# Router scores of a mixture layer from raw rows in groups of four tiles, and its split weights kept for a second layer

## What was changed

Both mixtures: TensorE turns the raw x in groups of four tiles, as each quarter of x arrives. The gate (times gamma, padded to 32 columns) is the loaded operand of the scores, which come out by expert in four groups of 32 partitions and are turned back, eight transposes in all; the mean is taken off afterwards by `mean * sum(gate*gamma)`, and the scale `rstd2` is made by quarter from the variance alone. ScalarE writes the normalised rows and issues their stores.

First mixture: GpSimd makes 9 of the 16 low parts; TensorE makes the other 7 as `ident*w + (-ident)*w_hi` in PSUM and ScalarE copies them out. During its tile loop, SyncE stores the four arrays of parts in 32 pieces of 512 KB, one after every second tile. Second mixture: these are loaded in 16 pieces of 1 MB, and nothing is split. The starting value of the sum (x) is stored after the weights' loads in both.

```diff
...
 LAG = 5
 XG = 3
-XF = 2
 HOT = 2
+GT = 4
+GROUPS = NT // GT
+GE = 32
 HOT_T = 4
 MIDDLE = N // 2 - 1
 ROUND = 6
@@ -97,6 +99,8 @@
         self.sem = sem
...
-            self.xf = [sb(f"xf{i}", [P, 4, C], F32) for i in range(XF)]
-            self.xt4 = [sb(f"xt4_{i}", [P, KC * P], F32) for i in range(4)]
+            self.shared = [sb(f"xt_xf_hot{i}", [P, KC * GT * P], F32) for i in range(HOT)]
+            self.xt4 = [x[:].rearrange("p (k n) -> p k n", k=KC) for x in self.shared]
+            self.by_expert = [sb(f"by_expert{i}", [P, 2 * P], F32) for i in range(2)]
+            self.minus = sb("minus_ident", [P, P], F32R)
+            self.fixed = sb("fixed", [P, 2, E], F32)
+            self.shift = sb("minus_mean_rstd", [P, NT], F32)
...
-    EARLY = (3, 4, 5, 6)
-    BEFORE_X = 6
-
-    def __init__(self, core, mem, tag, sums):
+    BY_POOL = 9
+    EARLY = (2, 3, 4, 5)
+    AHEAD = 3
+    BEFORE_RANKS = 4
+    PARTS = 4 * E
+        self.kept, self.from_kept = kept, from_kept
+        self.parts = [*mem.w1, *mem.w2]
+        self.xf = [*(mem.staged if from_kept else ()), *mem.shared]
...
         sp.wait_ge(c.const, c.CONSTS)
         sp.dma_start(self.xf_d[SPARE:ROWS, :].rearrange("(b p) c -> p b c", p=P),
                      c.zero_row[:].unsqueeze(1).to_broadcast([P, 2, XW])).then_inc(self.comb_stored, 16)
+        sp.dma_start(self.sums[0][SPARE:ROWS, :].rearrange("(b p) c -> p b c", p=P),
+                     c.zero_row[:, 0:C].unsqueeze(1).to_broadcast([P, 2, C])).then_inc(self.sum_started, 16)
+        self.load_weights(sp)
+        sp.wait_ge(self.comb_stored, 32)
         there = self.sums[0][0:N, :].rearrange("(t p) c -> p t c", p=P)
         for q in range(c.QUARTERS):
             cut = slice(q * NT // c.QUARTERS, (q + 1) * NT // c.QUARTERS)
             sp.dma_start(there[:, cut, :], c.x[:, cut, :]).then_inc(self.sum_started, 16)
-        for sum_d in self.sums[1:]:
-            zeros = c.zero_row[:, 0:C].unsqueeze(1).to_broadcast([P, NT, C])
-            sp.dma_start(sum_d[0:N, :].rearrange("(t p) c -> p t c", p=P), zeros).then_inc(self.sum_started, 16)
+        if not self.from_kept:
+            self.keep_weights(sp)
+
...
+    def load_weights(self, sp):
+
+        if self.from_kept:
+            for e in range(0, E, 2):
+                for p in range(4):
+                    cut = slice(e * WE, (e + 2) * WE)
+                    sp.dma_start(self.parts[p][:, cut].bitcast(F32), self.kept[p][:, cut]).then_inc(self.kept_in, 16)
+            return
+        for n in range(STAGED, 2 * self.NCH):
+            if n - STAGED < self.BY_POOL:
+                sp.wait_ge(self.lo_done, n - STAGED + 1)
+            else:
+                sp.wait_ge(self.lo_in_psum, n - STAGED - self.BY_POOL + 1)
+            self.load_chunk(sp, n)
+
+    def keep_weights(self, sp):
+
+        sp.wait_ge(self.hi_done, 2 * self.NCH)
+        sp.wait_ge(self.lo_done, self.BY_POOL)
+        sp.wait_ge(self.lo_left, 2 * self.NCH - self.BY_POOL)
+        for n in range(self.PARTS):
+            p, e = n % 4, n // 4
+            cut = slice(e * WE, (e + 1) * WE)
+            sp.wait_ge(self.y_done, 2 * n + 1)
+            sp.dma_start(self.kept[p][:, cut], self.parts[p][:, cut].bitcast(F32)).then_inc(self.kept_out, 16)
+
+    def wait_weights(self, eng):
+
+        if self.from_kept:
+            eng.wait_ge(self.kept_in, 16 * self.PARTS // 2)
+        else:
+            eng.wait_ge(self.lo_done, self.BY_POOL)
...
-
-    def act_split(self, act):
...
-
-        for n in range(STAGED - 1):
-            load(n)
-        for n in range(2 * self.NCH):
-            if self.BEFORE_X <= n < self.BEFORE_X + NT // 4:
-                for t in range(4):
-                    leave_psum(4 * (n - self.BEFORE_X) + t)
-            if n + STAGED - 1 < 2 * self.NCH:
-                if n:
-                    act.wait_ge(self.lo_done, n)
-                load(n + STAGED - 1)
-            w, c = (m.w1, n) if n < self.NCH else (m.w2, n - self.NCH)
+        return 16 * (self.c.QUARTERS + 1)
+
+    def scalar(self, act):
+
+        m, c, bank = self.m, self.c, self.c.bank
+        rows = self.xf_d[0:N, :].rearrange("(t p) c -> p t c", p=P)
+
+        def hi(n):
+            w, k = (m.w1, n) if n < self.NCH else (m.w2, n - self.NCH)
             act.wait_ge(self.staged_in[n % STAGED], 16 * (n // STAGED + 1))
-            act.activation(w[0][:, c * self.CH:(c + 1) * self.CH], m.staged[n % STAGED][:], ACT.Copy)\
+            act.activation(w[0][:, k * self.CH:(k + 1) * self.CH], m.staged[n % STAGED][:], ACT.Copy)\
                .then_inc(self.hi_done, 1)
 
-    def scalar(self, act):
-        self.act_split(act)
-        act.wait_ge(self.shifted, 1)
-        act.activation(self.m.ex[:], self.m.logits[:], ACT.Exp).then_inc(self.ex_ready, 1)
-        m = self.m
+        def low_part(n):
+
+            w, k = (m.w1, n) if n < self.NCH else (m.w2, n - self.NCH)
+            i = n - self.BY_POOL
+            act.wait_ge(self.lo_in_psum, i + 1)
+            act.activation(w[1][:, k * self.CH:(k + 1) * self.CH], c.pairs[i % 2], ACT.Copy).then_inc(self.lo_left, 1)
+
+        def leave_psum(g):
+
+            if g >= 2:
+                act.wait_ge(self.scored, g - 1)
+            for k in range(KC):
+                act.wait_ge(self.x_in_psum, KC * g + k + 1)
+                act.activation(m.xt4[g % 2][:, k, :], bank[2 * (g % 2) + k], ACT.Copy).then_inc(self.xt_ready, 1)
+
+        def leave_scores(q):
+
+            act.wait_ge(self.scored, 2 * (q + 1))
+            if q >= 2:
+                act.wait_ge(self.by_token, 2 * (q - 1))
+            act.activation(m.by_expert[q % 2][:], bank[4 + q % 2][:, 0:2 * P], ACT.Copy).then_inc(self.by_expert_ready, 1)
+
+        def normalise(g):
+
+            i, n = g % len(self.xf), g // len(self.xf)
+            act.wait_ge(self.shift_ready, g * GT * c.QUARTERS // NT + 1)
+            if i >= len(self.xf) - HOT:
+                act.wait_ge(self.scored, GROUPS)
+            if n:
+                act.wait_ge(self.xf_stored[i], 16 * n)
+            for k in range(GT):
+                t = GT * g + k
+                act.activation(self.xf[i][:, k * C:(k + 1) * C], c.x[:, t, :], ACT.Identity, scale=m.rstd[:, t:t + 1],
+                               bias=m.shift[:, t:t + 1]).then_inc(self.xf_ready, 1)
+            act.wait_ge(self.xf_ready, GT * (g + 1))
+            act.dma_start(rows[:, GT * g:GT * (g + 1), 0:C], self.xf[i][:].rearrange("p (t c) -> p t c", c=C))\
+               .then_inc(self.xf_stored[i], 16)
+
+        def weigh():
+            act.wait_ge(self.shifted, 1)
+            act.activation(m.ex[:], m.logits[:], ACT.Exp).then_inc(self.ex_ready, 1)
+
+        if not self.from_kept:
+            for n in range(STAGED):
+                self.load_chunk(act, n)
+            for n in range(self.AHEAD):
+                hi(n)
+        for q in range(c.QUARTERS):
+            if q and not self.from_kept:
+                hi(self.AHEAD + q - 1)
+            for g in range(2 * q, 2 * q + 2):
+                leave_psum(g)
+            if q:
+                leave_scores(q - 1)
+        leave_scores(c.QUARTERS - 1)
+        for g in range(2):
+            normalise(g)
+        if self.from_kept:
+            weigh()
+            for g in range(2, GROUPS):
+                normalise(g)
+        else:
+            n = self.AHEAD + c.QUARTERS - 1
+            hi(n)
+            hi(n + 1)
+            weigh()
+            g, lo = 2, self.BY_POOL
+            for n in range(n + 2, 2 * self.NCH):
+                hi(n)
+                if lo < n:
+                    low_part(lo)
+                    lo += 1
+                if g < GROUPS:
+                    normalise(g)
+                    g += 1
+            for n in range(lo, 2 * self.NCH):
+                low_part(n)
+            assert g == GROUPS
+        act.wait_ge(self.comb_ready, 1)
+        act.dma_start(rows[:, :, C:XW], m.logits[:]).then_inc(self.comb_stored, 16)
...
         for q in range(c.QUARTERS):
-            low_parts(range(done, self.EARLY[q]))
-            done = self.EARLY[q]
+            if not self.from_kept:
+                low_parts(range(done, self.EARLY[q]))
+                done = self.EARLY[q]
             cut = slice(q * NT // c.QUARTERS, (q + 1) * NT // c.QUARTERS)
             pool.wait_ge(self.var_ready, q + 1)
             pool.tensor_tensor(m.rstd[:, cut], m.var[:, cut], c.minus_half[:, cut], ALU.pow).then_inc(self.rstd_ready, 1)
-        low_parts(range(done, done + 2))
-        pool.wait_ge(self.var_ready, c.QUARTERS + 1)
-        pool.tensor_tensor(m.rstd2[:], m.var2[:], c.minus_half[:], ALU.pow).then_inc(self.rstd_ready, 1)
-        low_parts(range(done + 2, 2 * self.NCH))
-        for p in range(XF):
-            pool.wait_ge(self.xf_stored[p], 16 * (NT // 4 // XF))
+            pool.wait_ge(self.var2_ready, q + 1)
```

(210 more changed lines are left out.)

12 lines of the change are left out of this document (removed).

## What the kernel has to compute

```python
E, K, EPS = 8, 2, 1e-5
def ffn(x, ln_gamma, ln_beta, gate_w, w1, w2):
    xf = x.reshape(-1, 256)
    mu, var = mean(xf, -1), var(xf, -1)
    rn = (xf - mu) * rsqrt(var + EPS) * ln_gamma + ln_beta
    logits = rn @ gate_w.T                      # 8 experts
    probs = softmax(logits)
    rw, sel = top_k(probs, 2)
    comb = sum(one_hot(sel, E) * rw[..., None], axis=1)
    h = gelu(einsum('nc,efc->enf', xf, w1))     # 256 -> 512
    y = einsum('enf,ecf->enc', h, w2)           # 512 -> 256
    return einsum('enc,ne->nc', y, comb)

x = x + 0.5 * ffn(layernorm(x), ...)            # first mixture
x = x + attention(layernorm(x), ...)            # 16 heads, causal, 8 batches of 512
x = x + 0.5 * ffn(layernorm(x), ...)            # second mixture, same weights
```

## The kernel as it stood

| what | value |
|---|---|
| time, median of 3 runs | 1479.13 us (1474.79 to 1480.33) |
| the profiled execution, time / span | 1479.56 us / 1477.7 us |
| TensorE busy (matmul) | 1252.8 us, 85% |
| VectorE / ScalarE / GpSimd busy | 919.7 / 723.7 / 751.8 us |
| chain that ended last, by engine | PE 64%, DVE 16%, ACT 7%, issue 6%, DMA 3%, POOL 2% |
| DMA over the span | 134.71 MB, mean 91 GB/s |
| statistics in the first mixture (chain) | first 11.14 us, the last quarter's variance from 27.71 us, 0.72 us long |
| one low part of a chunk on GpSimd (`w_lo`) | 2.35 us |
| one high part of a chunk on ScalarE (`w_hi`) | 1.06 us |
| a chunk of 512 KB, issue to landing, first 60 us | 4.1 us median |
| first tile matmuls with the weights, first / second mixture | 111.68 / 1208.33 us |

### Profiler output for the unedited kernel

One profiled execution on the slowest core, in us unless ns is written; L12 is line 12 of the kernel. 1 busy time (PEld: TensorE's weight loads), 2 busy tenths in 40 slices (PEclk: granted clock), 3 DMA queues, 4 the chain that ended last, 5 costly groups with the idle time before them and its releaser, 6 DMA issues.

```text
span 1477.7 us, 30176 instructions
## 1 busy us (share of the span) xinstructions
PE 1252.8 (85%) x8674; PEld 1037.2 (70%) x8675; DVE 919.7 (62%) x2305; ACT 723.7 (49%) x1864; POOL 751.8 (51%) x614
## 2 busy tenths in 40 slices
PE   2819999999368999999999999999865549999997
PEld 2817888888346767677676777777645438888886
DVE  6483444444348787777777787877757554444443
ACT  3423333433246666666666666666623333333332
POOL 7705677776124343434343434344428416777775
PEclk9999999999679999999999999999995559999999
DMA  8543444444463416060432406051016434444444
GB/s 286 183 125 59 72 75 77 72 74 67 129 152 83 105 43 144 1 165 18 123 61 72 112 24 160 0 148 24 1 57 187 130 123 66 72 75 75 74 72 58
DMA packets 95364, 134.71 MB, mean 91 GB/s; under 512 B 17296, under 2 KB 61072, under 8 KB 95312
## 3 DMA queue, kind: packets, MB, share of 16 engines
q1 hardware_dynamic: 62912, 78.95, 20.7%
q0 software_dynamic: 27264, 37.82, 15.9%
q10 hardware_dynamic: 5136, 17.30, 3.8%
HBM read 72.16 MB, written 61.88 MB: 91 GB/s over the span
## 4 chain that ended last, share of the span: by engine, by line
PE 64%; DVE 16%; ACT 7%; issue 6%; DMA 3%; POOL 2%; POOLq 0%; SPq 0%; ACTq 0%; DVEq 0%; PEldq 0%
PE psum L73 14%; PE psum L75 12%; PE psum L74 12%; PE psum L1327 6%; ACT p_rows L1131 5%; DVE negmax L1222 5%; PE psum L677 4%; PE psum L1339 4%; PE psum L1266 3%; PE psum L604 3%; PE psum L671 2%; PE psum L597 2%; DVE p_rows L1155 2%; PE psum L1274 2%; DVE xf L577 1%
## 5 line engine op out<-in xcount | busy, mean ns | idle before, releaser
L1155 POOL TENSOR_SCALAR p_rows<-p_rows,factor 128x128 f32<-128x128 f32 (+3 forms) x256 | 273.4, 1086 | 412.6 <-DVE factor L1231 412.6
L1131 ACT ACTIVATE p_rows<-psum,negmax 128x512 f32<-128x512 f32 (+3 forms) x512 | 263.3, 534 | 126.1 <-DVE negmax L1222 126.1
L1222 DVE TENSOR_REDUCE negmax<-psum 128x1 f32<-128x512 f32 (+3 forms) x512 | 209.4, 481 | 51.3 <-PE psum L1274 51.3
L701 ACT ACTIVATE h<-psum 128x512 f32<-128x512 f32 x142 | 84.8, 597 | 317.8 <-PE psum L75 317.8
L727 DVE TENSOR_TENSOR xt_lo<-psum,xt_hi 128x256 fp32r<-128x256 f32 x142 | 60.3, 425 | 253.1 <-ACT xt_hi L705 249.8
L415 POOL DMA_INDIRECT xg<-moe_xf,ids x142 | 140.2, 987 | 123.0 <-DVE ids L583 68.9
L1327 PE MATMUL psum<-ident,p_rows 128*128 128x128 f32 x1280 | 165.7, 278 | 26.0 <-ACT p_rows L1131 22.9
L1327 PEld LDWEIGHTS psum<-ident,p_rows 128*128 128x128 f32 x1280 | 146.7, 142 | 42.8 <-ACT p_rows L1131 22.4
L73 PE MATMUL psum<-w_hi,ht_lo 128*128 x568 | 170.8, 301 | 0.2
L74 PE MATMUL psum<-w_lo,ht_hi 128*128 x568 | 158.9, 280 | 0.0
L75 PE MATMUL psum<-w_hi,ht_hi 128*128 x568 | 158.7, 279 | 0.0
(11 more groups left out here) (168 smaller groups left out, 2812.9 us busy)
## 6 DMA issues: line engine op xcount, KB each, us to landing
staged<-in_w ACTq DMA_DIRECT2D x32, 512.0 KB, 3.9
q_rows<-q_rows_d SPq DMA_DIRECT2D x64, 192.0 KB, 5.1
k_rows<-k_rows_d SPq DMA_DIRECT2D x64, 192.0 KB, 5.6
q_rows_d<-xn_or_qk SPq DMA_DIRECT2D x45, 256.0 KB
moe_xf<-xf SPq DMA_DIRECT2D x16, 512.0 KB, 4.4
k_rows_d<-qk_hi SPq DMA_DIRECT2D x30, 256.0 KB
x_rows<-in_x SPq DMA_DIRECT2D x4, 1024.0 KB, 14.0
x_after_first<-x_rows SPq DMA_DIRECT2D x4, 1024.0 KB, 8.8
```

Source lines behind the costliest of these rows:

```text
L1131: last = act.activation(m.rows_of(h)[:, IN_ROWS[i]:IN_ROWS[i] + (i + 1) * P], s[:, AT_QUERY[i]:AT_QUERY[i] + (i + 1) * P], ACT.Exp, bias=m ...
L1155: last = eng.tensor_scalar(m.rows_of(h)[:, cut], m.rows_of(h)[:, cut], m.factor[h % 2][:, i:i + 1], None, ALU.mult)
L1222: dve.tensor_reduce(m.negmax[:, i, h % GH:h % GH + 1], s[:, AT_QUERY[i]:AT_QUERY[i] + (i + 1) * P], AX.X, ALU.max, negate=True).then_inc(s ...
```

## On the chip

Run time went down by 2.3%.

| | median | lowest to highest | runs |
|---|---|---|---|
| before | 1479.73 us | 1474.79 to 1482.78 | 4 |
| changed | 1444.7 us | 1443.46 to 1445.27 | 4 |

The ratio is 0.9765, 95% interval 0.9737 to 0.9793: faster by 35 us. The profiled execution of the changed kernel has a span of 1441.7 us against 1477.7.

A forecast was written before the change was run, and what follows sets the result against it. It took the preparations to be bound by the chain from TensorE's scores through VectorE's choice and list to the first gather, the tile loop by TensorE. 1479 - 20 - 38 + 3 = 1424 us, range 1404 to 1448.

The forecast's parts named there:

- All three terms: First mixture's gather 20 us earlier, second mixture's 38 us earlier, stores in the first tile loop costing 3 us.
- First preparation: First mixture, up to its first gather: gather starts near 87 us instead of 106.8, 20 us gained.
- The logits: First mixture: scores can start at 11 us from raw x, so logits were expected near 37 us.
- the ranks then queue behind four low parts: First mixture, on TensorE: ranks wait for four low parts whose chunks load late, about 60 us instead of 80.3.
- The choice of experts: First mixture, after the logits: the choice was expected near 49 us.
- I allow 3 us: First tile loop: 32 stores of 512 KB, with DMA busy 0.41 of the time, add 3 us.
- The feared 4.1 us for each store: Tile loop: each store delays gathers and adds 4.1 us, 131 us more, giving 1552 us; chance of slower 0.04.
- Second preparation: Second mixture, up to its first gather: gather near 1165 us instead of 1203.4, 38 us gained.
- the logits: Second mixture: scores begin at once at 1100 us, logits near 1126 us instead of 1163.6.
- they land near 1157, just before the list is ready: Second mixture: 16.8 MB of kept parts and 4.2 MB of row stores take 57 us at 369 GB/s.

## Afterwards

### Why the prediction was right, and where its terms were off

The time was forecast as 1424 us with a range to 1448, and came out at 1444.7: the direction and the main terms hold, but the gain was 35 us of the forecast 55. All three terms were off to the same side (by 8.1, 6.5 and 4.1 us), so the time lies only 3.3 us inside the range. The main cause of the outcome is that in both mixtures the experts' scores no longer wait for normalised rows, tile by tile: they end at 37.2 us instead of 66.9 in the first and at 1114.7 instead of 1163.6 in the second. With everything but the keeping of the weights' parts the kernel took 1454.08 us, 27 us less than before, by 11.7 us in the first preparation (all that comes ahead of the first gather of rows) and 15.9 in the second. That run moves the normalising to ScalarE and seven low parts to TensorE as well; that the scores are what counts in it is read from the chains, not from a run of its own. Keeping takes another 18.0 us off the second preparation (87.3 to 69.3 us) and gives 7.4 us back in the first tile loop (268.2 to 275.6 us). It paid only together with the new scores: added alone to the kernel before it made that slower, 1498.3 us with all loads ahead of the row stores and 1483.98 us with two loads after each.

- First preparation, forecast 20 us, measured 11.9. The logits came as forecast (VectorE takes them at 38.3 us, forecast near 37). The term that was mis-sized: "the ranks then queue behind four low parts ... about 60 us". They came at 68.34. The wait was named, its size was not: the first low part began at 50.8 us, when its chunk had landed late and was rounded, and the later ones follow a round of ScalarE, which rounds a chunk (1.06 us), copies a low part (1.0) and writes and issues four tiles of rows (2.07 and 0.4), 4.4 us from one to the next. The choice of experts was late too, 56.6 us for the forecast 49, but the ranks had to wait until 67.7 us all the same. Counting the ranks ahead of the low parts did not help: the low parts then began 6.6 us later, behind the choice, the first gather came 6.7 us later, and the kernel took 1449.73 us.
- Stores of the kept parts in the first tile loop, allowed 3 us, measured 9.5 for the loop, of which 7.4 go when nothing is stored. This is the mis-sized term "I allow 3 us", which rested on the DMA share of 0.41 alone. With 8 of the 32 stores the time fell by 3.9 us and TensorE went back to 59.6 busy of 60 us after the last, as before the change. How a store stops TensorE stays open. The feared 4.1 us for each store did not come: it is about 0.2 us for each.
- Second preparation, forecast 38 us, measured 33.9. The scores were quicker than forecast: the logits are taken at 1116.4 us, forecast near 1126; counted from the end of attention that is 7.1 us quicker. The step that failed is that row stores and loads were added up by bytes, "they land near 1157, just before the list is ready", as if only their end mattered. The list itself waits 11.2 us for one row store, whose buffers it takes over, and that store took 22.6 us beside the loads, 12.1 of them in its issue on ScalarE. With half of the loads the wait was gone and the time 12.1 us less, 1432.58 us. That 33.9 came so near to 38 is partly luck: the quicker scores and the wait that was not foreseen nearly cancel.

The Trainium skill, "DMA: Bandwidth & Descriptors", section "Queues, rings and completion order", says that each DMA engine takes turns between queues packet by packet, so that a transfer on a queue of its own still shares the engines. The trace agrees in so far as it shows it: from 1098 to 1152 us SyncE's queue moved 17.31 MB in 2848 packets, ScalarE's 3.87 MB in 3887, and the store on the second of these took 22.6 us where such stores took a median of 4.4 before; the order of the packets is not shown.

The terms add up: -11.9 + 9.5 - 0.1 - 33.9 + 0.4 = -36.0 us, the difference of the two profiled spans.

### What to carry to other kernels

Ask of each transfer that a change adds who else has one in flight then, and which engine waits for that one: bytes over bandwidth gives the end of the batch, not the landing of the small store that the next step needs. When work is moved to another engine, add up that engine's whole round in program order, for here the round of 4.4 us, and not the moved copy of 1.0, set the pace. And test the parts of a change alone: here one part was a gain by itself, the other a loss by itself and a gain behind the first.

### What the runs showed that was not expected

On the chains, sixteen records of scores for four tiles, written to four groups of 32 partitions, took 0.57 to 0.62 us (one of them 1.01, at 28.5 us, with a granted clock of 0.69 from 20 to 30 us), against 0.65 us for each single tile before. The Trainium skill, "TensorEngine Tiling (Array Packing)", section "Overview", gives a theoretical speedup of up to four where a dimension is 32 or less. No run here tests it, for the operand that is loaded changed as well: before, tiles of x were loaded as weights, and PEld was busy 37.2 of 38 us from 28 to 66 us.

A low part on GpSimd takes 2.35 us; the matmuls with the identity and its negative took from 2.3 to 4.2 us on TensorE for the same chunk. The granted clock was 0.50, the 1.2 GHz level, when the first tile loop began, where the kernel before had 1.00; TensorE had been idle in 40 to 50 us and busy 10.8 of 25 us from 70 to 95. The first tile's matmuls stood 0.43 us apart in both kernels, the second tile's 0.43 after and 0.23 before. From the second tile's first matmul to the third's it took 4.43 us, against 3.16 before, the main part of the 2.1 us by which the loop without any stores was still longer.

From 1102 to 1144 us the loads and row stores together moved 394 to 437 GB/s, on one core alone; the highest ten microseconds looked at in the kernel before had 369.
